# A decoder block on one core: joined weights first, a shorter lead of maxima, more shared tiles in the search, the last expert's rows placed by matmuls

### Which function is being tuned?

```python
x = ln(x + attn(x))        # one head of 256: theta = 0.5 + .2 sigmoid(qk) + .15 tanh(qk) + .1 relu(qk); softmax(theta) @ v
x = ln(x + xattn(x, ctx))  # 16 heads of 16, 1601 keys from ctx, masked softmax
x = ln(x + ffn(x))         # 16 experts, each takes its 256 best tokens, plus a shared expert for all
# ffn: scores = softmax(x @ gate.T).T; weight, idx = top_k(scores, 256)
#      eo = (gelu(xg @ Wg.T) * (xg @ Wu.T)) @ Wd.T * weight      for xg = x[idx], each expert
#      out = zeros.at[idx].add(eo) + (gelu(x @ Sg.T) * (x @ Su.T)) @ Sd.T
```

### Which lines change?

The two weights of the first attention are loaded ahead of the context, turned ahead of the key groups, and joined after two of them; the first block of x is split inside the key groups (by ScalarE after the sixth, by VectorE after the seventh of eight).

```diff
-        groups = ck_groups[0:4]
-        groups += [("turn_q", 0, 0, BLK), ("turn_k", 0, 0, BLK)]
-        groups += ck_groups[4:6]
-        groups += [("join_qk", 0, 0, BLK), ("vectors", 0, 0, BLK)]
-        groups += ck_groups[6:]
+        groups = [("turn_q", 0, 0, BLK), ("turn_k", 0, 0, BLK)]
+        groups += ck_groups[0:2]
+        groups += [("join_qk", 0, 0, BLK)]
+        groups += ck_groups[2:4]
+        groups += [("vectors", 0, 0, BLK)]
+        groups += ck_groups[4:]
...
         def on_sync(sp):
+            for name, weight in (("q", s.w_q), ("k", s.w_k)):
+                sp.dma_start(w[name][:, :, :], weight).then_inc(loaded["wqk"], 16)
             sp.dma_start(w["ck"][:, :, :], s.w_ck).then_inc(loaded["ctx0"], 16)
             for a, n in keys:
                 sp.dma_start(ctxT[:, :, a:min(a + n, S2)], ...)
-                if a == BLK:
-                    for name, weight in (("q", s.w_q), ("k", s.w_k)):
-                        sp.dma_start(w[name][:, :, :], weight).then_inc(loaded["wqk"], 16)
...
+                    if nth == 5:            # ScalarE, in a key group
+                        x_block(0)
...
-                        x_block(0)          # ScalarE, at the first query group
                         x_block(1)
...
+                    if nth == CK - 2:       # VectorE, in a key group
+                        x_block(0)
                     if nth == CK - 1:
                         low_of_key(nth - 1)
                         low_of_key(nth)
-                        x_block(0)
                         x_block(1)
```

```diff
-LEAD = NCH + 14
+LEAD = NCH + 8
...
-                while rows_at <= k and done < len(pieces):
+                while rows_at <= k and done < len(pieces) and done < len(pieces) - 4 + k + 1 - rows_at:
                     piece, what = pieces[done]
                     piece(what)
                     done += 1
```

```diff
             s.shared_beside(pe, 8)
+            pe.wait_ge(z_ready, QT)
+            s.shared_beside(pe, 4)
...
-        FIRST_SPLITS = len(SHARED) - W_ALL
+        FIRST_SPLITS = len(SHARED) - 2 * W_ALL
...
             for nth in range(BITS):
-                shared_beside(pe, 2)
+                shared_beside(pe, 2 + nth % 2)
                 pe.wait_ge(compared, nth + 1)
```

```diff
-            sp.wait_ge(added, 16 * CT * E)
-            for n in range(NB):
-                sp.dma_start(s.act[:, QT * n:QT * (n + 1), :], rows(s.acc)...).then_inc(back[n], 16)
+            sp.wait_ge(added, 16 * CT * LAST)
+            for n in range(2):
+                half = slice(NT // 2 * n, NT // 2 * (n + 1))
+                sp.dma_start(s.act[:, half, :], rows(s.acc)[:, half, :]).then_inc(back[n], 16)
...
+            pool.wait_ge(w_low, W_ALL * LAST + W_PIECES)
+            pool.iota(column, pattern=[[1, T]], base=0, channel_multiplier=0).then_inc(const_step, 1)
             scatter(E - 2, 0, 2 * E - 2)
-            scatter(E - 1, 1, 2 * E - 1)
...
+            def add_last():
+                pe.wait_ge(h_ready, FT * E + 4)
+                pe.wait_ge(spread_made, SPREAD_PIECES)
+                pe.wait_ge(x_low, E + 1 + CT)
+                for t in range(NT):
+                    if t >= 8 and t % 2 == 0:
+                        pe.wait_ge(sum_taken, t // 2 - 3)
+                    for n, (a, c) in enumerate(((0, 0), (0, 1), (1, 0), (1, 1))):
+                        mm = pe.matmul(gu_ps[t // 2 % 4][:, t % 2, :], last_spread[:, c, t * P:(t + 1) * P], last_rows[:, a, c, :],
+                                       start=(n == 0), stop=(n == 3))
+                    if t % 2:
+                        mm.then_inc(sum_ready, 1)
...
+            for c in range(CT):                                   # ScalarE
+                act.wait_ge(d_ready, E + 1 + c)
+                act.activation(last_rows[:, 0, c, :], d_ps[1 - c][:, c, :], ACT.Identity, scale=xg[:, 1, c, D + LAST:D + E]).then_inc(x_high, 1)
+            for t in range(NT):
+                if t % QT == 0:
+                    act.wait_ge(scale_ready, t // QT + 1)
+                act.activation(s.act[:, t, :], s.act[:, t, :], ACT.Identity, bias=scale[:, 2, t:t + 1], scale=scale[:, 1, t:t + 1]).then_inc(normed, 1)
...
+            def add_rows(u):                                      # VectorE
+                dve.wait_ge(back[4 * u // NT], 16)
+                dve.wait_ge(sum_ready, u + 1)
+                dve.tensor_tensor(s.act[:, 2 * u:2 * u + 2, :], gu_ps[u % 4][:, :, :], s.act[:, 2 * u:2 * u + 2, :], ALU.add).then_inc(sum_taken, 1)
...
+            add_rows(0)
+            for u in range(NT // 2):
+                if u + 1 < NT // 2:
+                    add_rows(u + 1)
+                dve.wait_ge(sum_taken, u + 1)
+                for t in (2 * u, 2 * u + 1):
+                    ins = dve.bn_stats(all_stats[:, t, :], s.act[:, t, :])
+                link(ins)
+                for t in (2 * u, 2 * u + 1):
+                    ins = dve.bn_aggr(mvs[:, t, :], all_stats[:, t, :])
+                if u % 2:
+                    ins.then_inc(var_ready, 1)
```

More of the change, by code:

```diff
@@ L1049, in attend @@
         cv_filled = sem("cv_filled")
-        ones_in = sem("cq_ones_in")
         ring_ready = sem("ring_ready")
@@ L1109, in on_sync @@
                     for n in range(1, NB):
-                        stack_ones(sp, s, s.q_later[n][:, :, :], ones_in)
+                        stack_ones(sp, s, s.q_later[n][:, :, :], stacked[n])
                 if 1 <= it < NB:
@@ L1228, in ring @@
                     pe.wait_ge(stacked[0], 16 * (2 * len(Q_PARTS) + 2))
-                if kind == "chunk" and what == NG * NCH:
-                    pe.wait_ge(ones_in, 32 * (NB - 1))
                 if kind == "chunk" and what and what % (NG * NCH) == 0:
-                    pe.wait_ge(stacked[what // (NG * NCH)], 16 * 2 * len(Q_PARTS))
+                    pe.wait_ge(stacked[what // (NG * NCH)], 16 * (2 * len(Q_PARTS) + 2))
                 buffer_free(entry)
@@ L1294, in on_tensor @@
                     done += 1
+            assert done == len(pieces)
             pe.wait_ge(q_taken, KD * (NB - 1))
@@ L1639, in route_and_experts @@
         mvs = sb("mvs3", [P, NT, 2])
-        scale = sb("scale3", [P, 2, NT])
+        scale = sb("scale3", [P, 3, NT])
+        last_token = sb("last_token", [P, CT])
         x_ps = ps("xg_ps", [P, KD, CAP])
@@ L1708, in route_and_experts @@
         rows_out_free = sem("rows_out_free")
-        back = [sem(f"rows_back{i}") for i in range(NB)]
+        back = [sem(f"rows_back{i}") for i in range(2)]
         step = sem("n3_step")
@@ L1715, in route_and_experts @@
         stored = sem("stored")
+        spread_made = sem("last_spread_made")
+        sum_ready, sum_taken = sem("last_sum_ready"), sem("last_sum_taken")
+        LAST = E - 1
+        column = s.w_raw["gate"][:, 0:T].bitcast(I32)
+        last_spread = w_parts_at[0]["gate"]
+        last_rows = xgT[:, 0, :, :, :]
+        SPREAD_PIECES = 4
         rows = lambda ap: ap.rearrange("(t p) d -> p t d", p=P)
@@ L1733, in on_sync @@
                     load_weight(sp, s, name, e)
-            sp.wait_ge(added, 16 * CT * E)
-            for n in range(NB):
-                sp.dma_start(s.act[:, QT * n:QT * (n + 1), :], rows(s.acc)[:, QT * n:QT * (n + 1), :]).then_inc(back[n], 16)
+            sp.wait_ge(added, 16 * CT * LAST)
+            for n in range(2):
+                half = slice(NT // 2 * n, NT // 2 * (n + 1))
+                sp.dma_start(s.act[:, half, :], rows(s.acc)[:, half, :]).then_inc(back[n], 16)
             for n in range(NB):
@@ L1828, in on_gpsimd @@
                 pool.wait_ge(var_ready, n + 1)
-                norm_scale(pool, link, norm_consts(s, QT), mvs[:, part, 1], scale[:, 0, part], scale[:, 1, part]).then_inc(scale_ready, 1)
+                link(norm_scale(pool, link, norm_consts(s, QT), mvs[:, part, 1], scale[:, 0, part], scale[:, 1, part]))
+                link(pool.tensor_tensor(scale[:, 2, part], mvs[:, part, 0], scale[:, 1, part], ALU.mult))
+                pool.tensor_scalar(scale[:, 2, part], scale[:, 2, part], -1.0, None, ALU.mult).then_inc(scale_ready, 1)
         def shared_piece(pe, kind, at, part):
@@ L1897, in down, with down_last @@
                 mm.then_inc(d_ready, 1)
+            def down_last():
+                pe.wait_ge(w_low, W_ALL * E)
+                for c in range(CT):
+                    pe.wait_ge(out_ready, LAST + 1 + c)
+                    for i in range(FT):
+                        if c == 0:
+                            pe.wait_ge(h_low, FT * LAST + i + 3)
+                        mm = products(pe, d_ps[1 - c][:, c, :], both(lambda a: hidden[:, a, i, c * P:(c + 1) * P]),
+                                      both(lambda a: w_parts_at[1]["down"][:, a, i * D:(i + 1) * D]),
+                                      start=(i == 0), stop=(i == FT - 1))
+                    mm.then_inc(d_ready, 1)
+            def add_last():
[10 more added lines that the diff above has]
```

(50 more changed lines are left out.)

### What did one profiled run look like?

One profiled execution on the slowest core, in us unless ns is written; L12 is line 12 of the kernel. 1 busy time (PEld: TensorE's weight loads), 2 busy tenths in 40 slices (PEclk: granted clock), 3 DMA queues, 4 the chain that ended last, 5 costly groups with the idle time before them and its releaser, 6 DMA issues.

```text
span 1332.2 us, 25793 instructions
## 1 busy us (share of the span) xinstructions
PE 1254.7 (94%) x9870; PEld 835.1 (63%) x9870; DVE 1031.6 (77%) x1697; ACT 868.1 (65%) x1665; POOL 281.1 (21%) x430
## 2 busy tenths in 40 slices
PE   6999999988999999999999999998898999999990
PEld 4889889963444444444444444452458999999990
DVE  4578777866899999999999998346834888888863
ACT  3566767722688888888888888652225666666750
POOL 0025354523001100000000000013242333333323
PEclk8999999989799999999999999999998999999995
DMA  7920020063043300000000000122014666766634
GB/s 244 228 29 1 1 57 1 1 85 103 14 55 49 49 2 2 2 2 1 2 2 2 1 2 2 49 88 75 16 33 158 199 209 217 220 209 194 196 84 134
DMA packets 40657, 100.71 MB, mean 76 GB/s; under 512 B 7672, under 2 KB 23860, under 8 KB 34292
## 3 DMA queue, kind: packets, MB, share of 16 engines
q1 hardware_dynamic: 33900, 88.10, 22.1%
q0 software_dynamic: 6144, 8.65, 3.7%
q10 hardware_dynamic: 520, 2.67, 1.6%
HBM read 81.03 MB, written 18.12 MB: 74 GB/s over the span
## 4 chain that ended last, share of the span: by engine, by line
PE 88%; DVE 6%; ACT 3%; DMA 1%; POOL 1%; issue 1%; SPq 0%; DVEq 0%; POOLq 0%; ACTq 0%
PE o_ps L1256 17%; PE gu_ps L89 14%; PE e_ps L1271 11%; PE a_ps L1194 10%; PE d_ps L89 7%; PE scores L89 6%; PE y L89 6%; PE gu_ps L1837 3%; PE turned L670 2%; PE d_ps L1846 2%; PE pj L89 1%; PE e_ps L1168 1%; ACT xprobs L1350 1%; DVE chunk_max L1362 1%; PE pj L257 1%; PE a_ps L1217 1%
## 5 line engine op out<-in xcount | busy, mean ns | idle before, releaser
L1362 DVE TENSOR_REDUCE chunk_max<-a_ps 128x2 f32<-128x800 f32 (+1 forms) x512 | 481.1, 988 | 55.0 <-PE a_ps L1194 48.4
L1350 ACT ACTIVATE xprobs<-e_ps 128x512 f32<-128x512 f32 (+1 forms) x832 | 451.0, 596 | 101.3 <-PE e_ps L1271 95.4
L1256 PE MATMUL o_ps<-xprobs,cv 128*32 128x256 f32 (+1 forms) x3328 | 267.3, 393 | 4.7 <-ACT xout_sb L1338 3.9
L1194 PE MATMUL a_ps<-k_stack,q_stack 50*128 50x400 f32 (+1 forms) x768 | 155.9, 392 | 0.0
L1271 PE MATMUL e_ps<-q_stack,k_stack 52*128 52x512 f32 (+1 forms) x624 | 145.9, 449 | 0.0
L1256 PEld LDWEIGHTS o_ps<-xprobs,cv 128*32 128x32 f32 (+1 forms) x3328 | 65.7, 108 | 124.3 <-issue 69.9
L1194 PEld LDWEIGHTS a_ps<-k_stack,q_stack 50*128 50x128 f32 x768 | 73.2, 184 | 73.5 <-issue 39.5
L89 PE MATMUL gu_ps<-xgT,w_parts_gate 128*128 128x256 f32 x768 | 114.9, 286 | 4.3 <-DVE e_product L2069 3.4
L89 PE MATMUL gu_ps<-xgT,w_parts_up 128*128 128x256 f32 x768 | 114.2, 285 | 0.0
L1271 PEld LDWEIGHTS e_ps<-q_stack,k_stack 52*128 52x128 f32 (+1 forms) x624 | 68.1, 180 | 60.6 <-ACT xprobs L1350 45.0
L89 PEld LDWEIGHTS gu_ps<-xgT,w_parts_gate 128*128 128x128 f32 x768 | 103.0, 195 | 4.9 <-DVE e_product L2069 3.6
(11 more groups left out here) (262 smaller groups left out, 1811.7 us busy)
## 6 DMA issues: line engine op xcount, KB each, us to landing
w_raw_gate<-in_wg SPq DMA_DIRECT2D x16, 1024.0 KB, 5.2
w_raw_up<-in_wu SPq DMA_DIRECT2D x16, 1024.0 KB, 4.7
w_raw_down<-in_wd SPq DMA_DIRECT2D x16, 1024.0 KB, 4.9
q_stack<-q_parts SPq DMA_DIRECT2D x18, 256.0 KB, 9.7
k_parts<-cv SPq DMA_DIRECT2D x2, 1602.0 KB
q_parts<-q_part SPq DMA_DIRECT2D x6, 512.0 KB, 3.4
k_stack<-k_parts SPq DMA_DIRECT2D x6, 400.5 KB
k_stack<-k_parts ACTq DMA_DIRECT2D x6, 400.5 KB
```

Source lines behind the costliest of these rows:

```text
L1194: mm = pe.matmul(a_ps[place["chunk", c] % 2][:, BLK * ab:BLK * ab + b - a], queries(s, n, p)[rows, qt * P:(qt + 1) * P], s.k_stack[p // 4] ...
L1256: mm = pe.matmul(o_ps[VW * h:VW * (h + 1), at], s.cv[0:rows, j, G * g + h, :], probs[0:rows, (it * STEPS + j) % 2, h, at], start=(j == 0 a ...
L1350: act.activation(probs[0:rows, (it * STEPS + j) % 2, h, :], e_ps[at % 3][0:rows, :], ACT.Exp).then_inc(exp_done, 1)
L1362: dve.tensor_reduce(chunk_max[:, it % 2, 2 * pair:2 * pair + 2, qt, quarter], a_ps[at % 2][:, :].rearrange("p (a n) -> p a n", a=2)[:, :, ...
```

### What were the times without the change?

| | |
|---|---|
| median of 3 runs | 1331.45 us (1329.27 to 1331.63) |
| the profiled execution's own time | 1334.15 us |
| its span in the trace | 1332.2 us |
| mean granted TensorE clock | 0.969 of full |
| TensorE matmul busy (PE) | 1254.7 us (94%) |
| VectorE busy (DVE) | 1031.6 us (77%) |
| ScalarE busy (ACT) | 868.1 us (65%) |
| GpSimd busy (POOL) | 281.1 us (21%) |

### What happened to the run time?

Run time went down by 0.98%.

The changed kernel takes 1318.12 us (median of 4 runs, 1314.79 to 1318.98) against 1330.66 us of the kernel before on the same chip: a ratio of 0.9902, 95% interval 0.9884 to 0.9921, or 13 us. The profiled executions lie further apart than the medians (1334.15 and 1314.79 us), so their stages add up to 19.6 us; which part of that is the change is read stage by stage. In the profile after, TensorE is busy for 1259.3 us (96% of the span), VectorE 1028.9 (78%), ScalarE 877.4 (67%), GpSimd 282.8 (22%), at a mean granted clock of 0.981.

The account below looks back on a forecast made before the run. The prediction took TensorE, busy 94% of the span, as the limit, with waits at four places; its terms gave 22 us, discounted for overlap to 20, so 1311 us, 8 times in 10 within 1302 to 1321.

Parts of the forecast that it names:

- Opening: TensorE's pause before the query projections mostly closes by splitting x earlier (4.5 us), with part of their pace: 6 us.
- Entry to cross attention: Before the loop: six chunks move into it, 5.4 us, interleaving fills some 3, about 2 paid back: net 6 us.
- Search: In the search: extra shared pieces fill TensorE's 5.4 us wait for VectorE but lengthen the search: 3 us gained.
- Tail: After the last expert's rows: VectorE rounds replace scatter and reading back; last statistics about 1316 instead of 1323.86: 7 us.
- The slower case: In the loop: maxima return late, TensorE waits some 2 us in each of 15 iterations: 1340 us; slower 0.04.

### Why was the prediction right in kind and too large?

The forecast was 20 us less and the measurement is 13 us less. The main cause of the gain is two stages: the shared expert's pieces in the search (6.6 us) and the last expert's rows added by matmuls instead of through memory (5.7 us). With the extra pieces alone taken out, the stage from the logits to the first gathered rows went from 94.8 back to 101.4 us (101.7 before); with the old tail alone put back, the time from the last turn of gathered rows to the end went from 48.6 back to 54.3 us (54.3 before). The totals show neither part: the kernel's ratio to before was 0.9909 without the extra pieces and 0.9892 with the old tail, against 0.9902, since the stretch from the first tanh to the first exponential alone varies by 7.3 us between kernels whose program is the same there. The opening gives 2.4 us (one profile before against six after; no run put it back), the shorter lead about 1 by one pair of profiles. Together 15.7 us; the interval of the total is 10.5 to 15.4 us.

- *Opening, 6 us forecast, about 2.4 measured.* This is one of the two steps that failed. The first tanh starts at 49.6 us (mean of the six profiles with the change's order) instead of 51.9. The forecast took it that splitting x inside the key groups would close most of the pause of TensorE before the projections, 4.5 us. TensorE waited there for 4.3 us and still waits for 2.6, because the split stands behind the sixth key group, and the new order has made that one of the last things TensorE does; on both other engines it still comes behind their work on that group. With the split two groups sooner, and nothing else changed, the wait was 0.6 us and the first tanh came at 45.8 us, 6.1 before the old kernel's: the forecast sum was right for that order, not for this one. That the projections would come at a better pace was right in part. (The forecast calls their old 0.455 us each twice the pace of later ones; it is less than half of it, as 60 later ones took 11.27 us.) The 12 took 3.03 instead of 5.46 us, at a granted clock of 1.00 from 30 to 35 us where it was 0.50, which are the two levels of 2.4 and 1.2 GHz. But in three of the six profiles with the same order they took 4.34 to 4.58 us, at 0.67 to 0.76 there; in the other three the clock dropped ahead of the pause instead, and eight matmuls of the key groups took 5.25 us where they took 3.56. A drop that cost 1.3 to 1.7 us was left in each. Before the change the clock fell at 25 us, where TensorE ran out of work, and rose at 35 us, with TensorE busy from 29.63 on. The page "TensorE: Matmul & The Clock Gate" of the Trainium skill (Part 1) says that the slow level is the default and activity lifts it; that rise agrees. The drop of the changed kernel, from 21 to 25 us, came while TensorE was busy; nothing here explains it.
- *Entry to cross attention, net 6 us forecast, about 1 measured.* The other step that failed, by these profiles the larger miss. The entry itself, from the first tanh to the first exponential, gained 5.3 us by the run that put the long lead back (285.6 against 280.3 us), fewer than the 8 of the forecast; four more kernels with the short lead and the same program up to there took 275.7 to 283.0 us, so that this size is uncertain by some us. What the loop paid back is firmer: 4.2 us (552.0 against 547.8), not the 2 that were allowed, with 551.5 to 551.7 in four more kernels with the short lead and 547.6 in the old one. Each of its iterations takes 33.64 us instead of 33.43, 2.8 us over 13 of them; the other 1.4 us lie outside these 13. The forecast had counted the moved chunks and not what six fewer in hand do to every iteration. A place where the 0.21 us may arise shows in the timeline of the changed kernel: VectorE's joining of an iteration's maxima (0.22 us) now falls where it is followed by four chunks without a pause, and the weight load of a later chunk waits for it (the bracket is the idle time and what ended it).

```profile
493.13 0.22 DVE L1370 TENSOR_REDUCE neg_max<-chunk_max 128x16 f32<-128x64 f32 x1
493.26 3.68 DVE L1362 TENSOR_REDUCE chunk_max<-a_ps 128x2 f32<-128x804 f32 x4
...
495.20 0.19 PEld L1195 LDWEIGHTS a_ps<-k_stack,q_stack 50*128 50x128 f32 x2 [0.27 <-DVE chunk_max L1362]
```

  That the 0.21 us belong to the lead is shown (33.43 with the long one). That it is this joining is read from the timeline and was not tried by moving it. That it is the place of the turn of the maxima was tried and is not so: with the turn two chunks later the iteration was no shorter, 33.64 us even without its new wait of 0.6.
- *Search, 3 us forecast, 6.6 measured.* The mechanism was right: pieces taken from behind the search fill TensorE's waits there. The term was too small because it counted one group of waits and took off for a longer search. Idle time of TensorE in the stage fell by 4.6 us, and its busy time by 2.0 us, which fits pieces that follow each other directly (two in 1.82 us, a lone one 0.97).
- *Tail, 7 us forecast, 5.7 measured.* Right in mechanism; the size was off because the rounds of VectorE were taken as the limit. VectorE was done with the last statistics 15.1 us after the last down products, where the forecast has 14.7 (its 1323.86 for the old kernel's last statistics is GpSimd's step right behind them). But GpSimd's four chains of small steps run one behind the other, 3.28 us each, and the last one starts 1.4 us after those statistics; the change itself added two steps to each chain. Without these two the tail was 1.8 us shorter.
- *The slower case*, maxima that come back too late through memory, did not happen, but it was near: with their turn two chunks later TensorE waited 0.6 us per iteration, and the iteration took 34.24 us, though the total (0.9954, 0.9899 to 1.0009) is too scattered to tell it from the changed kernel's 0.9902. Turn, copy, issue and landing took 3.1 us, 1.9 of them from issue to landing of two transfers of 8 KB. The page "DMA: Bandwidth & Descriptors" of the Trainium skill (Anatomy of one DMA) gives a fixed part of about 2.0 us for a transfer that GpSimd issues; this one, of SyncE's queue, is close to it.
- *The range* held, since it allowed for parts that miss. The profiles' difference of 19.6 us is close to the forecast's 20, but not for its reasons: 3.7 us of it lie between the first and the last turn of gathered rows, which the forecast did not count. There TensorE's wait for the first expert's product fell from 3.39 to 1.53 us, and the clock did not drop behind it (0.85 from 1007 to 1030 us before, 1.00 from 997 to 1020 us after). All seven kernels with the earlier splits of that expert's weights are shorter in this stage, 267.2 to 269.1 us against 271.2, so part of it may well be the change's; no run took those splits back. The two waits (us in total, times, longest):

```profile
PE gu_ps L89 <- DVE e_product L2069: 3.4, 1, 3.4
PE gu_ps L89 <- DVE e_product L2130: 1.5, 1, 1.5
```

### What carries over to other kernels?

Before a split or load is called early, find the last thing it waits behind on its own engine in the new order; a place in the program is not a time. A shorter lead in front of a saturated loop does not only move work: here every iteration became 0.21 us longer, so price the period of the loop and not the moved chunks alone. And where a gain of a few us is at stake, cut the trace at work common to both kernels and undo one part at a time: loop, search and tail repeated within 0.5 us in the kernels whose edits and clock left them alone, where the totals' intervals were 5 to 15 us wide.

### What did the runs show of the hardware that was not expected?

The same program up to the same point took 275.7 to 283.0 us from the first tanh to the first exponential in five kernels that differ only later (280.3, 275.8, 283.0, 280.3, 275.7). The granted clock there differs with it: from 285 to 305 us it was 0.93, 1.00, 0.82, 0.92 and 1.00. These 7.3 us are as much as any part of this change. The Trainium skill's page "TensorE: Matmul & The Clock Gate" (Part 1) says that the pace of the same kernel's early matmuls varies from run to run; here it is seen in the middle of a program.

A GpSimd step on a tile of 128x4 took 0.21 us and the power 1.05 us, with 0.07 us between linked steps, so that nine steps for one column block cost 3.28 us, more than VectorE needed for the additions and statistics of 4 tiles (two rounds, 1290.77 to 1293.84 by the starts of the additions, 3.07 us).
